# One hT copy in four on VectorE, and the square roots behind the norms, in a pre-norm GNN layer

## The edit

The copy of ps_h to hT is done by VectorE for the first block of every four, in the step's place between the statistics and the add; ScalarE keeps the other three. TensorE waits on the semaphore of the engine that copied. On ScalarE the square root of a batch's variances stands behind the norms of its step instead of ahead of them.

```diff
+        def copied_by_dve(c):
+            return c % BATCH == 0
+
+        def wait_copied(eng, i, c):
+            i, c = i + c // U, c % U
+            if isinstance(i, int) and i < 0:
+                return
+            if copied_by_dve(c):
+                eng.wait_ge(hT_by_dve, i * UB + c // BATCH + 1)
+            else:
+                eng.wait_ge(hT_by_act, i * (U - UB) + c - c // BATCH)
...
 # VectorE
+            def copy_h(i, c):
+                dve.wait_ge(psh_ready, no(i, c) + 1)
+                at_least(dve, psu_ready, no(i, c) - 3)
+                ve.tensor_copy(hT[:, c % 4, :], ps_h[c % 2][:]).then_inc(hT_by_dve, 1)
...
             def step(i, c):
                 run(rows_stats, i, c)
+                if copied_by_dve((c - COPY_LAG) % U):
+                    run(copy_h, i, c, COPY_LAG)
                 run(add, i, c, ADD_LAG)
...
 # ScalarE
             def copy_h(i, c):
+                if copied_by_dve(c):
+                    return
                 act.wait_ge(psh_ready, no(i, c) + 1)
                 at_least(act, psu_ready, no(i, c) - 3)
-                sc.activation(hT[:, c % 4, :], ps_h[c % 2][:], ACT.Copy).then_inc(hT_ready, 1)
+                sc.activation(hT[:, c % 4, :], ps_h[c % 2][:], ACT.Copy).then_inc(hT_by_act, 1)
...
                 run(copy_h, i, c, COPY_LAG)
+                if not is_early(i, c - NORM_LAG):
+                    run(normalise, i, c, NORM_LAG)
                 if c % BATCH == BATCH - 1:
                     run(deviations, i, c)
-                if not is_early(i, c - NORM_LAG):
-                    run(normalise, i, c, NORM_LAG)
                 run(bias_relu, i, c, RELU_LAG)
...
 # TensorE, in transpose_and_sum and in up
-                at_least(pe, hT_ready, no(i, c) - 1)
+                wait_copied(pe, i, c - 2)
...
-                pe.wait_ge(hT_ready, no(i, c) + 1)
+                wait_copied(pe, i, c)
```

More of the change, by code:

```diff
@@ L232, in gnn_layer @@
         psh_ready = sem("psh_ready")
-        hT_ready = sem("hT_ready")
+        hT_by_act = sem("hT_by_act")
+        hT_by_dve = sem("hT_by_dve")
         psu_ready = sem("psu_ready")
```

## The computation

```python
h = jnp.maximum(_layernorm(x, axis=-1), 0.0)        # x: 100000 x 128, float32
# _L0_gnn_ref(h, edge_index, edge_attr, W1, b1, W2, b2, eps), 25000 edges, sorted by dst:
msg = jax.nn.relu(h[src] + edge_attr)
agg = jax.ops.segment_sum(msg, dst, num_segments=h.shape[0])
y = (1.0 + eps) * h + agg
y = jax.nn.relu(y @ W1 + b1)
out = x + (y @ W2 + b2)
```

## Baseline

| | before |
|---|---|
| time, median of 3 runs | 625.41 us (624.95 to 625.82) |
| the profiled execution: time, span | 624.51 us, 622.8 us |
| PE busy | 569.7 us, 91% |
| ACT busy | 569.2 us, 91% |
| DVE busy | 534.8 us, 86% |
| POOL busy | 393.4 us, 63% |
| granted TensorE clock | 1.0 of full speed |
| hT copies on ScalarE | 196, 115.6 us, 590 ns each |

### One profiled run, no edit

How to read it: one execution, slowest core, us unless ns; L and a number is a source line. 1 busy time by engine, 2 the same in 40 slices (tenths; PEclk the granted TensorE clock), 3 DMA queues, 4 the chain that set the end, 5 groups by cost and what they waited for, 6 DMA issues and landing times.

```text
span 622.8 us, 15742 instructions
## 1 busy us (share of the span) xinstructions
PE 569.7 (91%) x3631; PEld 456.1 (73%) x3631; DVE 534.8 (86%) x1377; ACT 569.2 (91%) x1332; POOL 393.4 (63%) x617
## 2 busy tenths in 40 slices
PE   1008999999999999999999999999999999999997
PEld 0006787788787787887887887877887878878886
DVE  4847999899999899899899899898898898998874
ACT  1575599999999999999999999999999999999993
POOL 7669867757666766766686776766766677632100
PEclk9999999999999999999999999999999999999999
DMA  8467789988989989988888989989889889886424
GB/s 258 141 190 225 234 278 284 298 273 280 292 285 292 301 264 289 295 271 295 282 259 296 301 265 291 292 269 294 285 266 306 284 270 306 262 250 207 128 102 158
DMA packets 123885, 162.22 MB, mean 260 GB/s; under 512 B 19987, under 2 KB 58128, under 8 KB 123852
## 3 DMA queue, kind: packets, MB, share of 16 engines
q10 hardware_dynamic: 53122, 99.67, 48.3%
q1 hardware_dynamic: 64458, 49.32, 26.1%
q0 software_dynamic: 6272, 12.86, 6.9%
HBM read 97.39 MB, written 64.40 MB: 260 GB/s over the span
## 4 chain that ended last, share of the span: by engine, by line
PE 64%; DVE 13%; issue 6%; ACT 6%; POOL 4%; ACTq 3%; DMA 2%; DVEq 0%; SPq 0%; POOLq 0%
PE ps_u L1101 22%; PE ps_o L1111 21%; PE ps_h L1094 10%; PE ps_h L1086 8%; DVE sel L805 4%; DVE stats L634 3%; PE ps_o L1107 2%; ACT hT L976 2%; DVE m_lo L795 2%; ACT m_hi L971 2%; POOL xs_t L508 2%; ACTq L943 1%; ACTq L366 1%; POOL z_t L525 1%; ACT h_t L963 1%
## 5 line engine op out<-in xcount | busy, mean ns | idle before, releaser
L963 ACT ACTIVATE h_t<-x_t,nbias,rstd 128x128 f32<-128x128 f32 x784 | 321.6, 490 | 3.0 <-DVE nbias L784 2.4
L1111 PEld LDWEIGHTS ps_o<-w_sb,uT 128*128 128x128 f32 x1568 | 205.4, 191 | 81.8 <-issue 71.3
L508 POOL DMA_INDIRECT xs_t<-in_x,ind_t x196 | 198.8, 1014 | 41.6 <-issue 37.4
L1101 PE MATMUL ps_u<-hT,w_sb 128*128 128x512 f32 x392 | 207.2, 610 | 5.9 <-ACT hT L976 4.0
L1111 PE MATMUL ps_o<-w_sb,uT 128*128 128x128 f32 x1568 | 206.3, 275 | 0.0
L825 DVE TENSOR_TENSOR o_t<-ps_o,x_t 128x512 f32<-128x512 f32 x196 | 133.5, 681 | 60.9 <-PE ps_o L1111 58.0
L1086 PE MATMUL ps_h<-ident,h_t 128*128 128x128 f32 x784 | 118.6, 274 | 34.6 <-issue 34.6
L634 DVE BATCH_NORM_STATS2 stats<-x_t 128x6 f32<-128x256 f32 x392 | 146.8, 416 | 0.0
L981 ACT ACTIVATE uT<-ps_u,b_sb 128x512 f32<-128x512 f32 x196 | 133.0, 679 | 2.9 <-PE ps_u L1101 2.9
L1094 PE MATMUL ps_h<-sel,m_hi 128*128 128x344 f32 (+1 forms) x392 | 125.4, 334 | 0.3 <-DVE m_lo L795 0.3
L976 ACT ACTIVATE hT<-ps_h 128x512 f32<-128x512 f32 x196 | 115.6, 590 | 5.0 <-PE ps_h L1094 4.7
(11 more groups left out here) (83 smaller groups left out, 252.0 us busy)
## 6 DMA issues: line engine op xcount, KB each, us to landing
out<-o_t ACTq DMA_DIRECT2D x97, 512.0 KB
x_t<-in_x ACTq DMA_DIRECT2D x91, 512.0 KB, 5.5
v_t<-msgs SPq DMA_DIRECT2D x294, 66.0 KB
msgs<-z_t SPq DMA_DIRECT2D x48, 264.0 KB
ea_t<-in_edge_attr SPq DMA_DIRECT2D x48, 256.0 KB, 5.4
xs_t<-in_x,ind_t POOLq DMA_INDIRECT x196, 3.5
x_t<-in_x SPq DMA_DIRECT2D x6, 512.0 KB, 10.1
ind_t<-in_indices SPq DMA_DIRECT2D x43, 4.0 KB, 5.2
```

What stands on the lines that cost most here:

```text
L508: pool.indirect_dma_start(out=xs_t[:, slot, j, :], out_offset=None, in_=x, in_offset=bass.IndirectOffsetOnAxis(ap=ind_t[:, slot, 0, j:j + ...
L963: last = sc.activation(h_t[:, c % H_SLOTS, j, :], x_t[:, c, j, :], ACT.Relu, bias=nbias[:, k, o + j:o + j + 1], scale=rstd[:, k, o + j:o + ...
L1101: te.matmul(ps_u[c % 2][:], w1_sb[:], hT[:, c % 4, :], start=True, stop=True).then_inc(psu_ready, 1)
L1111: last = te.matmul(ps[:, 128 * j:128 * j + 128], uT[:, c % 4, 128 * j:128 * j + 128], w2_sb[:], start=(j == 0 and not b2_by_pe(i, c)), sto ...
```

## On the chip

Run time went up by 8.8%.

The kernel after takes 680.23 us (675.45 to 684.76, four runs) against 625.18 us before (624.76 to 625.82): a ratio of 1.0879, with an interval of 1.0797 to 1.096. The forecast was 627.0 us, with a range up to 632.

What follows compares the result with a forecast made beforehand. The prediction took a loop through VectorE's copy and TensorE as the bound: 11.72 us per four blocks against 11.63, about 3.5 us over some 41 batches, 1 to 2 us regained elsewhere; forecast 627.0 us, range 617 to 632.

Steps and rivals of the forecast that it cites:

- only the moved work and its waits set the time: Whole kernel: the prediction counted only engine work and waits between engines, giving 627.0 us.
- The sum: Batch of four blocks: 5.66, 3.40, 0.66, 0.05 and 1.95 us make 11.72 us, against 11.63 before.
- ScalarE gets free: ScalarE: one hT copy in four leaves it, some 0.5 us of 11.6; alone it would allow about 11.0 us.
- VectorE's copy stands too late and closes a loop through TensorE: VectorE's copy follows its heaviest stretch; up product waits for it, next add for the down product: 11.72 us per four blocks.
- the waiting add to the one two steps on: VectorE: from the add that waited for the down product to the add at 395.80, 5.66 us.
- the up product's start to the next add: TensorE to VectorE: from the up product's start through the down product's end to the next add, about 1.95 us.
- The 3.40 to the copy: VectorE: from the add at 395.80 to the new copy's place at 399.20, 3.40 us.
- the 0.05 from the copy's end to the up product: VectorE to TensorE: the up product starts 0.05 us or so behind the end of a copy.
- where 3.5 were forecast: Some 41 batches with edge work: the loop through VectorE's copy costs about 3.5 us in total.
- the roots' place is worth little: ScalarE: with the root behind the norms, its short wait for statistics should vanish; no separate gain was given.
- the other side: VectorE's copy makes its date, TensorE nears 11.3 us per four blocks: about 614 us; faster by over 0.2% had chance 0.34.

## Looking back

### Why the prediction was wrong

The main cause of the loss is one that the prediction doesn't have: the change moved ScalarE's loop by seven places in its instruction stream, from the 200th instruction to the 193rd, and from there each return of the loop waits about 5 us for code. Seven idle instructions ahead of the loop took the changed kernel from 680.2 to 646.6 us, and 121 idle instructions put into the kernel before, with no other change, took it from 624.6 to 659.9 us. The second cause, 29 us, is that the copy stands too late in VectorE's step: that is how far the changed kernel with the idle instructions (646.6) lies above the kernel before with its roots moved alone (617.4). The roots' new place pays 7 us back. These three are differences along one row of kernels, so that 33.7 + 29.2 - 7.3 comes near the 55.1 us measured proves nothing by itself. What shows that the first two are separate is that the seven idle instructions were worth 34.5 us where the copy stood ahead of the statistics and 33.7 where it stood behind them.

**That only the moved work and its waits set the time.** Wrong, and this is the step that failed. The sum had terms for ScalarE, VectorE and TensorE and none for the code. The five waits of 4.6 to 5.4 us make 25 us, and TensorE stood for 19.4 of them. The rest of the 33.7 comes behind each, and no run takes it apart: the trace shows that a TensorE that has stood for 3.95 us runs its next products at half the clock (the granted clock of 175 to 180 us is 0.50, or 1.2 GHz; an up product takes 2.07 us in place of 1.02), and that the engines take some steps to fall into line. With the loop back at the 200th instruction the transfers of the instruction queue fell from 46 to 21 and the clock rose from 0.979 to 0.999. The Trainium skill, "Runtime: NRT & Kernel Launch", section "Instruction fetch mechanics", says that an engine other than TensorE holds 512 instructions in blocks and that a taken branch whose target isn't in this window must fetch it first. The traces agree: a loop of 457 instructions that begins at the 200th returned without a wait, and begun at the 260th or the 321st it waited; so did one of 445 from the 193rd. The page gives blocks of 16 KiB, or 256 instructions. Here the transfers that came with the returns were of 8,192 bytes each, and the long wait came back with the loop's head 128 instructions further on, so in this case the measurement speaks for half that size. (The profile's other instruction queue, which had 12 transfers before and after, moved 16,384 bytes with each.)

**That ScalarE gets free.** Right: it fell from 99% busy to 92% with the loop's code in its old place.

**That VectorE's copy stands too late and closes a loop through TensorE.** The mechanism was right, its size too small. The forecast had 11.72 us for four blocks; with the code cost taken out, adds that waited stand at 200.63 and 248.62 four batches apart, 12.00 us each. Two terms were mis-sized. From the waiting add to the one two steps on the forecast took 5.66 us from a single batch; the middle value over 38 batches is 5.84, and it was 5.84 in the kernel before too. From the up product's start to the next add it had 1.95, and it is 2.06. The 3.40 to the copy and the 0.05 from the copy's end to the up product were right (3.39 and 0.05). Over 41 batches the 0.37 us above the 11.63 of before make 15 us, where 3.5 were forecast. The start was left out as well: the first up products wait up to 2.60 us for VectorE's copy, and the thirteenth add of VectorE begins 3.8 us later than in the kernel before. So even without the code cost the kernel, at 646.6 us, lies above the 632 us at which the forecast's range ended. That the copy's place and not its work is the cost is shown by moving it: put ahead of the statistics of its step, 1.0 us earlier, the kernel with the code in its old place took 615.3 us in place of 646.6.

**That the roots' place is worth little.** Wrong in size. The short wait for statistics was seen and no gain for the batches was put in the sum. Alone, the roots behind the norms took the kernel to 617.4 us, 7.3 below the one before. ScalarE was 99% busy, and its root began 0.68 us behind the start of the copy ahead of it, where a norm begins 0.48 behind. With the roots moved, four blocks take 11.45 us in place of 11.62 from 100 to 560 us, so nearly all of these 0.2 us went into the rhythm of all engines.

**That the other side would be about 614 us.** This was the way of a copy that makes its date, with TensorE as the limit, and its price was right: 615.3 us with the copy placed earlier and the loop's code where it had been. The change as it was made met neither condition.

How long a return waits depends on the place of the loop's head. Sixty idle instructions in the kernel before gave waits of 1.6 to 1.9 us at the return and 14.1 us in all, and 121 gave 3.7 to 4.6 us and 35.2 in all, with 47 transfers in both. With sixty, one transfer of code began before ScalarE went on, at each of the five returns; with 121, and in the changed kernel, it was two, 2.1 to 3.4 us apart. This is what a head a few instructions ahead of a block's end would do, which needs that block and then the next. Where the blocks' ends lie in the stream was not measured, so the reason for the second transfer stays an inference.

### What to carry to other kernels

When a change makes a long loop longer or shorter (some 450 instructions here), or moves its start, look at the instruction queue's transfers and at "issue" waits once a round before explaining the time by the work: a few idle instructions ahead of the loop tell the two apart in one run. A stage given to an engine with free time must also be placed where its consumer doesn't wait for it; put it ahead of the work of its step that has later dates. On an engine that is 99% busy, 0.2 us lost in every batch of 11.6 us is a real cost, and moving the instruction that waits behind work that is ready takes it away.

### What the runs showed of the hardware

- The place of code has a price of its own: the kernel before, with its work untouched, took 624.6, 638.8 and 659.9 us with 0, 60 and 121 idle instructions ahead of ScalarE's loop, and the transfers of the instruction queue were 21, 47 and 47. The idle instructions themselves fell into a wait for VectorE's first statistics, of 9.67 us before, and showed no delay of their own: the instruction behind that wait began at 15.26 us before, at 15.37 us with sixty and at 15.30 us with 121.
- A fetch at a loop's return is shown on the waiting engine only as "issue" (5.04 us), and on the others as a wait for the engine ahead of them: 3.95 us on TensorE, 4.89 us on VectorE. The transfers themselves stand in the instruction queue: 8,192 bytes each, five in each of five rounds of ScalarE's loop of 445 instructions, and none from 157 to 518 us where the loop was not fetched again.
- After 3.95 us without work, up to 175.89 us, TensorE's granted clock was 0.50 from 175 to 180 us and 0.83 from 180 to 185 us. A shorter stop lowered it too: with sixty idle instructions TensorE stood for 2.20 us up to 240.53, and the clock was 0.69 from 240 to 245 us and 0.96 from 245 to 250.
